# Ratio attention: the copy of the value sums out of PSUM moved from VectorE to ScalarE

## Chip, cores and metric
One core of a Trainium2 chip runs the whole program: a transformer block with two kinds of attention, in float32 with some bfloat16 operands. The metric is the device time in microseconds, taken as the median of the runs. The profile is of one execution.

## What is computed
The block normalises x (4096 tokens of 256 channels), runs a "ratio attention" with 16 heads of 16 channels, and then two layers of window attention and a gated MLP. The change lies in the ratio attention alone:

```python
q = jax.nn.elu(q) + 1
k = jax.nn.elu(k) + 1
rot_q = apply_rope(q)
rot_k = apply_rope(k)
attn_num = jnp.einsum('bhid,bhjd->bhij', rot_q, rot_k)
attn_denom = jnp.einsum('bhid,bhjd->bhij', q, k)
attn_weights = attn_num / attn_denom
out = jnp.einsum('bhij,bhjd->bhid', attn_weights, v)
```

There is no softmax: a weight is one score divided by another, and the weighted values are summed over all 4096 keys.

## The kernel before
The function `ratio_attention` works in bodies: 16 heads times 8 chunks of 512 queries are 128 bodies, and each engine runs the same hardware loop over them with its own written order, held together by semaphores. A body covers 4096 keys in 32 tiles of 128 keys. Two tiles are a unit (16 units), four tiles a quad (8 quads).

For a unit, TensorE (PE) makes the denominators of two tiles in one half of `ps_d` (L541; two halves alternate). ScalarE (ACT) takes the reciprocal square root of both from PSUM into a slot of `y` (L609, "the root"). The square of it is the reciprocal of the denominator: GpSimd (POOL) squares 11 of the 16 units (L523), ACT squares units 1, 4, 7, 10 and 13 (L617), each one root later than its own. For a tile, PE makes the numerators in one of three banks `ps_n` (L547), and VectorE (DVE) multiplies them by the squared root into `wt` (L645, "the product"). For a quad, PE multiplies four tiles of `wt` by the values and adds into `ps_o` (L554, "the values"; they are float32 and appear as 8 matmuls).

PE's order is written out by hand. In quad k it issues numerator, denominators of unit 2k+3, two numerators, denominators of unit 2k+4, numerator, and then the values of the quad before. So quad 0 issues the denominators of units 3 and 4 and then the last values of the body before; quad 1 those of units 5 and 6 and then, with a fresh sum, the first values of this body. A denominator of unit u waits until the root of unit u-2 has emptied its half of `ps_d`.

Between the last values of the old sum (end of quad 0) and the first of the new (end of quad 1), `ps_o` must be copied to `osb` in SBUF: `copy_out(n)`. It waits for the count of value matmuls that quad 0 completes (`av_done`), and for the store of the sum before (`out_stored`). Before the change DVE does it, in front of its product of tile 5 (`COPY_AT = 5`), and once more behind the loop. PE waits for it (`out_copied`) before the values of quad 1. SP waits for the same count and issues four stores of 16 rows (L489). In every sixteenth body POOL also stages the values of the next two heads into `v_pair` (L530), for which PE waits at the same place.

Of the kernel before, what the change touches and what calls it, by code (L numbers as in the profile page):

```python
# [6 lines left out]
ACT = mybir.ActivationFunctionType  # L7
# [19 lines left out]
BODIES = H * NC  # L27
TILES = NB
UNITS = TILES // 2
YRING = 8  # L30
WRING = 8
NRING = 3
AHEAD = 3
GROUPS = 4
QUADS = TILES // GROUPS
COPY_AT = 5
STAGE_AT = 5
ACT_SQ = (1, 4, 7, 10, 13)
POOL_SQ = tuple(u for u in range(UNITS) if u not in ACT_SQ)
# [14 lines left out]
ONE = 1  # L54
# [373 lines left out]
def ratio_attention(nc, a, v_all, parts, groups_out):  # L428
# [3 lines left out]
    with ExitStack() as t:  # L432
        def sb(name, shape, dt=F32):
            return t.enter_context(nc.sbuf_tensor(name, shape, dt))

        def sem(name):
            return t.enter_context(nc.semaphore(name))
# [8 lines left out]
        osb = sb("osb", [P, CH])  # L446
        ps_d = t.enter_context(nc.psum_tensor("ps_d", [P, 2, 2, CH], F32))
        ps_n = t.enter_context(nc.psum_tensor("ps_n", [P, NRING, CH], F32))
        ps_o = t.enter_context(nc.psum_tensor("ps_o", [P, CH], F32))
# [5 lines left out]
        w_ready, av_done = sem("w_ready"), sem("av_done")  # L455
        out_copied, v_staged, out_stored = sem("out_copied"), sem("v_staged"), sem("out_stored")
# [13 lines left out]
        def sq_wait(eng, n, u):  # L470
            if u in POOL_SQ:
                eng.wait_ge(sq_pool, n * len(POOL_SQ) + POOL_SQ.index(u) + 1)
            else:
                eng.wait_ge(sq_act, n * len(ACT_SQ) + ACT_SQ.index(u) + 1)

        @block.sync
        def _(sp):
            def load_head(row, at):
                for (dst, f, qk, order) in ((qf, 0, 0, QPART), (kf, 0, 1, KPART), (qr, 1, 0, QPART), (kr, 1, 1, KPART)):
                    for g, part in enumerate(order):  # L480
                        rows = parts[part][2 * (2 * f + qk):2 * (2 * f + qk) + 2].rearrange("m p n -> (m p) n")
                        sp.dma_start(dst[g * E:(g + 1) * E, ds(at, N)], rows[ds(row, E), :]).then_inc(head_loaded, 16)

            def store(m, row, par, col):

                sp.wait_ge(out_copied, m + 2)
                for g in range(GROUPS):
                    at = (2 * g + par) * E
                    sp.dma_start(groups_out[g, ds(row, E), ds(col, CH)], osb[at:at + E, :]).then_inc(out_stored, 16)  # L489

            def head(h, par, load_next):
                row, nxt = sp.snap(h * E), sp.snap(h * E + E)
                if load_next:

                    sp.wait_ge(num_done, h * (NC * TILES) + 1)
                    sp.wait_ge(head_loaded, h * (16 * LOADS) + 16 * LOADS)
                    load_head(nxt, (1 - par) * N)
                else:

                    sp.wait_ge(head_loaded, 16 * LOADS * H)  # L500
                    sp.sem_inc(head_loaded, 16 * LOADS)
                with sp.Fori(0, NC) as ic:
                    store(h * NC + ic, row, par, sp.snap(ic * CH))

            load_head(0, 0)
            with sp.Fori(0, H // 2 - 1) as h2:
                for par in range(2):
                    head(h2 * 2 + par, par, True)
            with sp.Fori(H // 2 - 1, H // 2) as h2:
                for par in range(2):  # L510
                    head(h2 * 2 + par, par, par == 0)
            sp.wait_ge(out_stored, 16 * GROUPS * BODIES + STORED0)
# [87 lines left out]
        @block.scalar  # L600
        def _(act):
            act.preload_act_table(ACT.Abs_reciprocal_sqrt)
            act.sem_inc(rsqrt_done, RS0)

            def rsqrt(n, u):
                act.wait_ge(den_done, n * UNITS + (u + 1))

                act.wait_ge(w_ready, n * TILES + (2 * (u - YRING) + 2 + W0))
                nc.scalar.activation(y[:, u % YRING], ps_d[:, u % 2], ACT.Abs_reciprocal_sqrt).then_inc(rsqrt_done, 1)  # L609

            with act.Fori(0, BODIES) as n:
                for u in range(UNITS):
                    rsqrt(n, u)
                    q = u - 1
                    if q in ACT_SQ:
                        act.wait_ge(rsqrt_done, n * UNITS + (q + 1 + RS0))
                        nc.scalar.activation(y[:, q % YRING], y[:, q % YRING], ACT.Square).then_inc(sq_act, 1)  # L617

            act.wait_ge(rsqrt_done, BODIES * UNITS + RS0)
            act.sem_inc(rsqrt_done, AHEAD - 2)  # L620

        @block.vector
        def _(dve):
            dve.wait_ge(cleared, 2)
            dve.sem_inc(w_ready, W0)
            dve.sem_inc(av_done, AV0)
            dve.sem_inc(out_stored, STORED0)

            def copy_out(n):

                dve.wait_ge(av_done, n * TILES + WRING)
                dve.wait_ge(out_stored, n * (16 * GROUPS) + ONE)
                nc.vector.tensor_copy(osb[:], ps_o[:]).then_inc(out_copied, 1)

            with dve.Fori(0, BODIES) as n:
                for tile in range(TILES):
                    u = tile // 2
                    if tile == COPY_AT:
                        copy_out(n)
                    dve.wait_ge(num_done, n * TILES + (tile + 1))  # L640
                    if tile % 2 == 0:
                        sq_wait(dve, n, u)

                    dve.wait_ge(av_done, n * TILES + (tile + 1))
                    nc.vector.tensor_tensor(wt[:, tile % WRING, :], ps_n[:, tile % NRING, :],  # L645
                                            y[:, u % YRING, tile % 2, :], ALU.mult).then_inc(w_ready, 1)
            copy_out(BODIES)


def close_attention(nc, a, c, s, weights, xT, f0, groups_in):  # L650
# [873 lines left out]
def build(nc, a, out):  # L1524
    parts = [nc.dram_tensor(f"qk_part{n}", [4 * DH, P, N], BF16, kind="Internal").ap() for n in range(NPART)]
    groups = nc.dram_tensor("value_groups", [GROUPS, D, N], F32, kind="Internal").ap()
    with ExitStack() as ctx:
        stage = {"PROJECT": PROJECT, "CLOSE": CLOSE, "WINDOW": WINDOW, "MLP": MLP}
        stage = {k: {n: ctx.enter_context(nc.semaphore(f"{k.lower()}_{n}")) for n in names} for k, names in stage.items()}
        c = load_constants(nc, ctx, a, stage)  # L1530
        xT = ctx.enter_context(nc.sbuf_tensor("xT", [P, DH, N], F32))
        with ExitStack() as first:
            v_all = first.enter_context(nc.sbuf_tensor("v_all", [P, NB, D], F32))
            project_qkv(nc, a, c, stage["PROJECT"], xT, v_all, parts)
            ratio_attention(nc, a, v_all, parts, groups)
        f0 = ctx.enter_context(nc.sbuf_tensor("f0", [P, DH, FCOLS], F32))
        f1 = ctx.enter_context(nc.sbuf_tensor("f1", [P, DH, 1 + N], F32))
        weights = LayerWeights(nc, ctx, a, stage["WINDOW"], stage["MLP"])
        close_attention(nc, a, c, stage["CLOSE"], weights, xT, f0, groups)
        for layer in range(L):  # L1540
            window_attention(nc, a, c, stage["WINDOW"], weights, layer, f0, f1)
            gated_mlp(nc, c, stage["MLP"], weights, layer, f0, f1, xT, out)
# [60 lines left out]
```

## Time and profile before
| | us |
|---|---|
| median of 3 runs | 5087.77 |
| lowest and highest run | 5086.07, 5091.33 |
| the profiled execution, its own time | 5092.08 |
| its span, first to last instruction | 5090.0 |
| TensorE busy | 4770.4 |
| VectorE busy | 3764.7 |
| ScalarE busy | 3471.5 |
| GpSimd busy | 3102.0 |

The ratio attention's loop lies between about 326 and 3252 us of the span. An engine's busy time is read against the stretch in which it works, and a wait against who stands behind it; idle time of an engine that nobody waits for costs nothing. The end of a matmul in the trace is modelled, its start is recorded.

### The profile page before, as it was taken

To read this page: it belongs to the slowest core of one execution; us is meant where nothing else is said; L and a number is where in the kernel's file an instruction comes from. 1 tells how busy PE (TensorE), PEld (TensorE's weight loads), DVE (VectorE), ACT (ScalarE), POOL (GpSimd) and SP (SyncE) were. 2 spreads that over 40 slices of the span, in tenths; PEclk is the share of its full clock that TensorE was granted. 3 is DMA by queue.
4 is the path that set the end of the run, shared out by engine and by line. 5 is a ranking of instruction groups with operands and counts; after the bars stand their busy time and mean duration, and the time that the engine had idled before them with its cause. 6 is when DMAs were issued, how large, how long until landed. Compare 5 with 4: busy or idle time off the path is not lost. (4 is left out here: it accounts for less than half of the span.)

```text
span 5090.0 us, 103039 instructions
## 1 busy us (share of the span) xinstructions
PE 4770.4 (94%) x24966; PEld 2003.3 (39%) x24966; DVE 3764.7 (74%) x5602; ACT 3471.5 (68%) x4551; POOL 3102.0 (61%) x2038
## 2 busy tenths in 40 slices
PE   6759999999999999999999999769999898999899
PEld 3313333333333333333333333237776344777544
DVE  4748888888888888888888888656666225666432
ACT  3548888888888888888888888525555223555432
POOL 2359999999999999999999999522222102222110
PEclk9879999999999999999999999889999899999999
DMA  3450220122022022022102200230000000000000
GB/s 108 136 92 6 31 30 13 24 31 28 8 31 30 6 30 31 6 30 31 23 13 30 31 6 5 72 105 4 4 4 2 18 0 24 4 4 4 1 13 21
DMA packets 103330, 138.59 MB, mean 27 GB/s; under 512 B 41004, under 2 KB 76928, under 8 KB 97152
## 3 DMA queue, kind: packets, MB, share of 16 engines
q1 hardware_dynamic: 103296, 138.18, 13.4%
q8 instruction: 16, 0.26, 0.0%
q14 instruction: 18, 0.15, 0.0%
HBM read 91.97 MB, written 46.14 MB: 27 GB/s over the span
## 5 line engine op out<-in xcount | busy, mean ns | idle before, releaser
L523 POOL TENSOR_TENSOR y<-y 128x1024 f32<-128x1024 f32 x1408 | 2651.9, 1895 | 288.4 <-ACT y L609 262.1
L645 DVE TENSOR_TENSOR wt<-ps_n,y 128x512 f32<-128x512 f32 x4096 | 2542.5, 682 | 359.8 <-PE ps_n L547 313.0
L609 ACT ACTIVATE y<-ps_d 128x1024 f32<-128x1024 f32 x2048 | 2005.6, 1021 | 378.1 <-PE ps_d L541 370.2
L547 PE MATMUL ps_n<-qr,kr 96*128 x4096 | 1397.6, 382 | 0.0
L541 PE MATMUL ps_d<-qf,kf 96*128 (+1 forms) x4102 | 1225.1, 380 | 0.3 <-ACT y L609 0.3
L554 PE MATMUL ps_o<-wt,v_pair 128*32 128x512 f32 x8200 | 1092.9, 605 | 5.7 <-POOL v_pair L530 2.2
L547 PEld LDWEIGHTS ps_n<-qr,kr 96*128 x4096 | 395.6, 97 | 1294.7 <-issue 1041.3
L617 ACT ACTIVATE y<-y 128x1024 f32<-128x1024 f32 x640 | 673.5, 1052 | 0.0
L541 PEld LDWEIGHTS ps_d<-qf,kf 96*128 (+1 forms) x4102 | 399.8, 98 | 379.8 <-issue 51.0
L1130 ACT ACTIVATE wa_pr<-wa_sm,wa_mn 128x256 f32<-128x256 f32 x512 | 254.2, 497 | 323.7 <-DVE wa_mn L1213 323.7
L957 POOL TENSOR_TENSOR wa_u<-wa_u,wa_vs 128x256 f32<-128x256 f32 x64 | 46.7, 730 | 660.4 <-DVE wa_vs L1181 660.4
L1000 PE MATMUL wa_ps_p<-w_qkv_l,wa_hst 128*128 128x512 f32 x768 | 370.3, 619 | 14.5 <-POOL wa_hst L943 14.5
L1497 DVE SCALAR_TENSOR_TENSOR mlp_hm<-mlp_ps_a,b,mlp_ge 128x512 f32<-128x512 f32 x96 | 71.9, 749 | 324.0 <-PE mlp_ps_a L1385 316.0
L554 PEld LDWEIGHTS ps_o<-wt,v_pair 128*32 128x32 f32 x8200 | 161.3, 108 | 369.4 <-issue 264.4
L1458 ACT ACTIVATE mlp_ge<-mlp_ps_g,b 128x512 f32<-128x512 f32 x96 | 65.9, 687 | 342.4 <-PE mlp_ps_g L1385 342.4
L1041 PEld LDWEIGHTS wa_ps_ov<-wa_vv,wa_pT 128*128 128x128 f32 x2048 | 243.3, 192 | 30.8 <-issue 30.8
L1338 POOL TENSOR_TENSOR mlp_sqsum<-mlp_sq 128x512 f32<-128x512 f32 x16 | 20.3, 1267 | 376.4 <-ACT mlp_sq L1435 376.4
L1041 PE MATMUL wa_ps_ov<-wa_vv,wa_pT 128*128 (+1 forms) x2048 | 242.8, 272 | 1.1 <-issue 1.1
L1000 PEld LDWEIGHTS wa_ps_p<-w_qkv_l,wa_hst 128*128 128x128 f32 x768 | 137.9, 192 | 185.3 <-issue 185.3
L1385 PE MATMUL mlp_ps_g<-mlp_hn,w 128*128 128x512 f32 (+1 forms) x384 | 186.2, 608 | 7.5 <-DVE mlp_hn L1488 7.5
L1137 ACT ACTIVATE wa_pT<-wa_ps_t 128x1024 f32<-128x1024 f32 x128 | 131.1, 1024 | 88.2 <-PE wa_ps_t L1027 88.2
L1208 DVE TENSOR_TENSOR wa_sm<-wa_ps_sc,wa_masks 128x1024 f32<-128x1024 f32 x128 | 156.1, 1220 | 43.6 <-PE wa_ps_sc L1018 43.4
(145 smaller groups left out, 3982.4 us busy)
## 6 DMA issues: line engine op xcount, KB each, us to landing
qk_part<-p SPq DMA_DIRECT2D x24, 1024.0 KB, 4.5
value_groups<-osb SPq DMA_DIRECT2D x512, 32.0 KB, 1.6
og<-value_groups SPq DMA_DIRECT2D x32, 512.0 KB, 7.8
qf<-qk_part SPq DMA_DIRECT2D x96, 128.0 KB, 4.5
kf<-qk_part SPq DMA_DIRECT2D x96, 128.0 KB, 7.8
qr<-qk_part SPq DMA_DIRECT2D x96, 128.0 KB, 11.1
kr<-qk_part SPq DMA_DIRECT2D x96, 128.0 KB, 14.4
xn<-in_L_attn_x SPq DMA_DIRECT2D x8, 512.0 KB, 5.8
```

The source lines that it names most:

```text
L523: nc.gpsimd.tensor_tensor(y[:, r], y[:, r], y[:, r], ALU.mult).then_inc(sq_pool, 1)
L541: mm = nc.tensor.matmul(ps_d[:, u % 2, j, :], kf[:, ds(k_at + (2 * u + j) * P, P)], qf[:, ds(q_at, CH)], start=True, stop=True)
L547: nc.tensor.matmul(ps_n[:, tile % NRING, :], kr[:, ds(k_at + tile * P, P)], qr[:, ds(q_at, CH)], start=True, stop=True).then_inc(num_done, 1)
L554: nc.tensor.matmul(ps_o[32 * g:32 * g + 32, :], v_pair[:, tile, :], wt[:, tile % WRING, :], start=(quad == 0), stop=(quad == QUADS - 1)).t ...
L609: nc.scalar.activation(y[:, u % YRING], ps_d[:, u % 2], ACT.Abs_reciprocal_sqrt).then_inc(rsqrt_done, 1)
L617: nc.scalar.activation(y[:, q % YRING], y[:, q % YRING], ACT.Square).then_inc(sq_act, 1)
L645: nc.vector.tensor_tensor(wt[:, tile % WRING, :], ps_n[:, tile % NRING, :], y[:, u % YRING, tile % 2, :], ALU.mult).then_inc(w_ready, 1)
L1000: mm = nc.tensor.matmul(ps_p[:, n, :], hst[:, par, k, :], w[:, k, n * INNER:(n + 1) * INNER], start=(k == 0), stop=(k == DH - 1))
L1041: mm = nc.tensor.matmul(ps_o[:, h // 2, (h % 2) * FD:(h % 2 + 1) * FD], pT[:, g, r * 2 + xx, slot, :], vv[:, ds(at[slot] + h * FD, FD)], s ...
L1130: nc.scalar.activation(pr[:, g, hh, :], sm[:, g, hh, :], ACT.Exp, bias=mn[:, g, hh:hh + 1], scale=-1.0, accum_out=den[:, par, h:h + 1]).th ...
L1208: nc.vector.tensor_tensor(sm[:, g].rearrange("p (r x) n -> p r x n", r=2), ps_s[:].rearrange("p r (x n) -> p r x n", x=2), bcast(bcast(mas ...
L1385: return nc.tensor.matmul((ps_g if n else ps_a)[at:at + size, x % 2, :], w1[:, k, n * HID + lo:n * HID + lo + size], hn[:, par, k, :], sta ...
```

## The change
`copy_out` moves from DVE's program to ACT's, as an activation with the function Copy, with the same two waits. `COPY_AT` now counts units instead of tiles: the copy stands between the root of unit 3 and that of unit 4. The copy behind the loop moves to the end of ACT's program. Nothing else changes.

```diff
-COPY_AT = 5
+COPY_AT = 4
326.50:332.10 5.60, 5.60 (x17) 1.25 (x16) 2.67 (x4) 4.14 (x5) 5.04 (x3) 0.50 0.73 114 ACT
+            def copy_out(n):
+
+                act.wait_ge(av_done, n * TILES + WRING)
+                act.wait_ge(out_stored, n * (16 * GROUPS) + ONE)
+                nc.scalar.activation(osb[:], ps_o[:], ACT.Copy).then_inc(out_copied, 1)
+
             with act.Fori(0, BODIES) as n:
                 for u in range(UNITS):
+                    if u == COPY_AT:
+                        copy_out(n)
                     rsqrt(n, u)
...
             act.sem_inc(rsqrt_done, AHEAD - 2)
+            copy_out(BODIES)
326.50:332.10 5.60, 5.60 (x17) 1.25 (x16) 2.67 (x4) 4.14 (x5) 5.04 (x3) 0.50 0.73 114 DVE
-            def copy_out(n):
-
-                dve.wait_ge(av_done, n * TILES + WRING)
-                dve.wait_ge(out_stored, n * (16 * GROUPS) + ONE)
-                nc.vector.tensor_copy(osb[:], ps_o[:]).then_inc(out_copied, 1)
-
...
-                    if tile == COPY_AT:
-                        copy_out(n)
...
-            copy_out(BODIES)
```

## Rows read from the trace of the kernel before
**Rows 1.** The page's busy times: engine, us, share of the span, instructions.
```profile
PE 4770.4 (94%) x24966; PEld 2003.3 (39%) x24966; DVE 3764.7 (74%) x5602; ACT 3471.5 (68%) x4551; POOL 3102.0 (61%) x2038
```
**Rows 2.** Stretches (loop, body 52): us, busy PE, PEld, DVE, ACT, POOL, granted clock.
```profile
344.80:3266.50 2921.70, 2900.80 (x16311) 878.78 (x16308) 2596.45 (x4205) 2556.88 (x2673) 2644.89 (x1411) 1.00 0.15 22
1516.16:1538.96 22.80, 22.77 (x133) 6.91 (x129) 20.38 (x34) 20.10 (x23) 20.73 (x12) 1.00 0.02 6
```
**Rows 3.** Waits, loop: who, for whom, us in total, times, longest.
```profile
PEld ps_o L554 <- DVE osb L633: 59.7, 127, 0.7
...
PE ps_o L554 <- POOL v_pair L530: 2.2, 7, 0.3
```
**Rows 4.** Timeline of PE, quads 0 to 2 of body 52: start, us, what.
```profile
1517.69 0.38 PE L547 MATMUL ps_n<-qr,kr 96*128 x1
1518.01 1.06 PE L554 MATMUL ps_o<-wt,v_pair 128*32 128x512 f32 x8
1519.00 0.39 PE L547 MATMUL ps_n<-qr,kr 96*128 x1
1519.23 0.59 PE L541 MATMUL ps_d<-qf,kf 96*128 x2
...
1520.09 0.59 PE L541 MATMUL ps_d<-qf,kf 96*128 x2
1520.52 0.38 PE L547 MATMUL ps_n<-qr,kr 96*128 x1
1520.93 1.07 PE L554 MATMUL ps_o<-wt,v_pair 128*32 128x512 f32 x8
...
1523.02 0.60 PE L541 MATMUL ps_d<-qf,kf 96*128 x2
```
**Rows 5.** Timeline of ACT, body 52: roots 3 and 4, root 5, square 4, root 6.
```profile
1517.11 1.94 ACT L609 ACTIVATE y<-ps_d 128x1024 f32<-128x1024 f32 x2
...
1519.94 1.02 ACT L609 ACTIVATE y<-ps_d 128x1024 f32<-128x1024 f32 x1 [0.89 <-PE ps_d L541]
1520.86 1.05 ACT L617 ACTIVATE y<-y 128x1024 f32<-128x1024 f32 x1
1521.81 1.02 ACT L609 ACTIVATE y<-ps_d 128x1024 f32<-128x1024 f32 x1
```
**Rows 6.** Timeline of DVE, body 52: product of tile 4, then the copy.
```profile
1519.59 0.69 DVE L645 TENSOR_TENSOR wt<-ps_n,y 128x512 f32<-128x512 f32 x1 [0.35 <-PE ps_n L547]
1520.19 0.68 DVE L633 COPY osb<-ps_o 128x512 f32<-128x512 f32 x1
```
**Rows 7.** Timeline of PE and ACT, body 52: denominators 12, root 12, denominators 14.
```profile
1528.68 0.59 PE L541 MATMUL ps_d<-qf,kf 96*128 x2
...
1530.39 1.02 ACT L609 ACTIVATE y<-ps_d 128x1024 f32<-128x1024 f32 x1
...
1531.55 0.60 PE L541 MATMUL ps_d<-qf,kf 96*128 x2
```
**Rows 8.** Groups of ACT's instructions by form: busy us, mean ns, idle before.
```profile
L1458 ACT ACTIVATE mlp_ge<-mlp_ps_g,b 128x512 f32<-128x512 f32 x80 | 55.0, 687 | 295.7 <-PE mlp_ps_g L1385 295.7
L1121 ACT ACTIVATE wa_qT<-wa_ps_t 128x512 f32<-128x512 f32 x64 | 38.2, 598 | 54.3 <-PE wa_ps_t L1009 54.3
L1143 ACT ACTIVATE wa_oTb<-wa_ps_ov 128x512 f32<-128x512 f32 x64 | 37.9, 592 | 16.0 <-PE wa_ps_ov L1048 16.0
...
L1160 ACT ACT_TABLE_LOAD x2 | 2.6, 1283 | 10.2 <-PEq L852 7.6 <-PEq L653 2.6
```
**Rows 9.** Timeline of all engines, end of the loop: last values, last copy.
```profile
3250.21 1.06 PE L554 MATMUL ps_o<-wt,v_pair 128*32 128x512 f32 x8 [0.23 <-DVE wt L645]
3251.42 0.69 DVE L633 COPY osb<-ps_o 128x512 f32<-128x512 f32 x1 [1.27 <-PE ps_o L554]
```
**Rows 10.** Busy time by stretch, the loop's first 5.6 us; columns as before.
```profile
326.50:332.10 5.60, 5.60 (x17) 1.25 (x16) 2.67 (x4) 4.14 (x5) 5.04 (x3) 0.50 0.73 114
```
**Rows 11.** Timeline of PE, the first values in the loop.
```profile
330.25 1.94 PE L554 MATMUL ps_o<-wt,v_pair 128*32 128x512 f32 x8
```

## Prediction
> **What bounds the kernel now.** I read the busy shares first [rows 1]: TensorE (PE) 94%, and no other engine near it. Then the busy time by stretch [rows 2]: in the loop of the ratio attention PE is busy 2900.8 of 2921.7 us at a granted clock of 1.00 (the 2.4 GHz level), and 22.77 of 22.80 us in one body, while ScalarE (ACT), VectorE (DVE) and GpSimd (POOL) have 20 to 21 us of work in those 22.8. So a body is as long as PE's row of matmuls and what PE waits for. The reader should see there that ACT is idle for 2.7 us of a body: by sums, 0.6 us more fits.
>
> Sums don't decide, though; order does. The list of waits [rows 3] says that PE's value matmuls waited for the copy 59.7 us over 127 bodies, 0.47 us each. The order of PE's matmuls in one body [rows 4] shows how much of that is real: from the last numerator of a quad to its values it is 1518.01 - 1517.69 = 0.32 us without the copy and 1520.93 - 1520.52 = 0.41 us with it. So DVE's copy costs the path 0.09 us in a body; the rest of its 0.68 us disappears in time in which DVE waits for PE, 0.35 us ahead of a quad [rows 6].
>
> **Part 1: what is taken away.** 128 copies of 0.68 us in the loop and one behind it [rows 6]. They go off an engine that waits for PE anyway, so they are worth the 0.09 us of PE's wait and not 0.68. Even that isn't all to be had: the second denominator of quad 2 (unit 8, at 1523.02 [rows 4]) needs the root of unit 6, which ends at 1521.81 + 1.02 = 1522.83 [rows 5], and PE starts a denominator no sooner than 0.14 us after its root (unit 12's ends at 1530.39 + 1.02 = 1531.41, unit 14's denominator starts at 1531.55 [rows 7]). That is 1522.97, so PE could gain at most 1523.02 - 1522.97 = 0.05 us.
>
> **Part 2: what ACT now waits for.** So far ACT does the root of unit 3, and at once that of unit 4: two from 1517.11 to 1519.05 [rows 5], the second from 1519.05 - 1.02 = 1518.03. The new copy stands between them, and waits for the value matmuls that PE issues at the end of quad 0 and that end at 1518.01 + 1.06 = 1519.07 [rows 4]. While ACT stands there, the roots of units 4, 5 and 6 and the square of unit 4 are queued behind it, ready or not: unit 12's denominator ended at 1528.68 + 0.59 = 1529.27, but its root started only at 1530.39, behind the square that precedes it in the program [rows 7]. The steps, in the clock of body 52:
> - ACT starts a root 0.12 us after PE's denominator ends (1519.23 + 0.59 = 1519.82, root at 1519.94 [rows 4, 5]); with the same step the copy starts at 1519.19.
> - The copy on ACT: the same shape from PSUM takes 592 to 598 ns (L1143, L1121) [rows 8]; I take 0.60. The next instruction on ACT starts 0.10 us before the end of the one ahead (1519.94 + 1.02 = 1520.96 against 1520.86 [rows 5]). Root 4 thus starts at 1519.69 instead of 1518.03, 1.66 us late, and ends at 1520.71.
> - Who waits for root 4: PE's denominator of unit 6, which writes the same half of PSUM. It starts at 1520.09 [rows 4]; root 4 ended at 1519.05, and PE needs 0.14 us after it, so the slack is 0.90 us. A slip of 1.66 us exceeds it by 0.76: the denominator starts at 1520.85.
> - From there it is 1520.52 - 1520.09 = 0.43 us to the numerator and the undisturbed 0.32 us to the values [rows 4]: 1521.60 instead of 1520.93. As the wait for the copy falls away, the body grows by 0.67 us, not 0.76.
> - What is late next: root 5 at 1520.61, square 4 at 1521.53, root 6 at 1522.48 (the steps of 0.92 and 0.95 in [rows 5]), ending at 1523.50; unit 8's denominator may start at 1523.64. PE reaches it at 1521.60 + (1523.02 - 1520.93) = 1523.69. The slack is 0.05 us, so nothing is added there. POOL's squares wait for the same roots and slip by the same 0.67 us as PE, and so do DVE's products after them.
>
> PE has no idle time later in the body with which to catch up [rows 2], so the 0.67 us is added to each body. In 7 bodies (where the values of the next pair of heads are staged) PE already waits 0.3 us ahead of those values for POOL [rows 3]; that wait now runs beside the new one, and they cost 0.36. Sum: 121 x 0.67 + 7 x 0.36 = 84 us. The last copy, behind the loop, waits alone for PE [rows 9] and changes by 0.1 us. The stores that SP queues behind the copy can start some 1 us earlier in a body, and nobody waits for them: the only wait that the rows show ahead of a copy is that of the last one, for PE [rows 9].
>
> **Unknown costs and their bounds.** (a) From the end of the values to the copy's start no row shows ACT. DVE's own last copy started 0.15 us after them (3250.21 + 1.06 = 3251.27, 3251.42 [rows 9]), a product on DVE 0.20 us after its numerator (1519.00 + 0.39 = 1519.39, 1519.59 [rows 4, 6]), a root on ACT 0.12 us after its denominator. I take 0.12, as it is the same engine; the bounds are 0.07 (DVE's 0.15 less the 0.08 by which ACT is quicker) and 0.20. (b) The copy: 0.59 (L1143) to 0.69 us (L1458, with a bias operand) [rows 8]. (c) The overlap with the next root: 0.10 us, or none, as a copy in front of a root isn't in this trace. Together a body grows by 0.61 to 0.94 us, the whole by 121 x 0.61 + 7 x 0.30 = 76 to 121 x 0.94 + 7 x 0.63 = 118 us. A gain is excluded as long as the copy waits for quad 0's values: the wait alone, 1518.03 to 1519.19 = 1.16 us, is more than the slack of 0.90, even with a copy that costs nothing.
>
> A rule speaks against the change at another place. For the same 128 x 512 the rows have ACT at 0.60 us and DVE at 0.68 [rows 6, 8]. The Trainium skill, page "ScalarE: Activation LUTs", section "Rules for kernel authors", gives relu, max, min, add and mul to VectorE, as per element faster (up to about three times in bf16); carried over to this float32 copy out of PSUM, the rows don't agree. By the rule ACT's copy would cost at least DVE's 0.68, which is 0.08 us more in each body, 10 us in all, inside the range.
>
> The profiled execution has a span of 5090.0 us and a time of 5092.1; the sum is made on it, and it lies 4.3 us above the median of 5087.8. I add the 84 us to the median: 5171.8, taken as **5171 us**; 76 and 118 give 5164 and 5206.
>
> **Rivals.**
> 1. *Not slower: the copy's wait is over before ACT gets there.* If the count that it waits for were reached with the values of the quad before, the copy would run at 1518.03, and root 4 slips by the 0.50 us of the copy alone, less than its slack of 0.90. Then PE wins the 0.05 us a body, 6 us: 5081 us, and in no case more than 0.09 x 128 = 12 us: 5076. The point from which it decides: the copy must start by 1518.03 + 0.40. For it: the loop's trace doesn't show when DVE's copy was released, since it stood behind a product anyway. Against: the count in the code is the one after quad 0, and the last copy was released by PE [rows 9]. Chance 0.06.
> 2. *A copy between roots needs a function table.* A load takes 1283 ns [rows 8]; one for the copy and one for the root make root 4 later by 2.57 us in each body: 128 x 2.57 = 329 us more, about 5500 us. Against: the window attention has two loads in all (L1160), though its copies (L1121, L1143) mix with other functions [rows 8]. Chance 0.03.
> 3. *PE's longer pause lowers its clock.* The granted clock was 1.00 through the loop, though PE's waits for the copy were up to 0.7 us [rows 2, 3]. At the 1.2 GHz level (granted clock 0.50 [rows 10]) eight value matmuls took 1.94 us instead of 1.06 [rows 4, 11], 1.83 times as long. A tenth of the loop at that level is 292 x 0.83 = 242 us more, about 5413 us. The new pause is 0.76 us in 23.5. Chance 0.03.
> 4. *ACT doesn't catch up*, and root 6 holds PE again in quad 2, where the slack is 0.05 us. If each step of ACT is 0.1 us dearer, 13 to 38 us come on top: up to 5209. Against: ACT is idle for 0.89 us before root 5 [rows 5], and again later in the body. Chance 0.04.
>
> **How the numbers follow.** The forecast has 0.84, and its bounds 5164 to 5206 hold nearly all of it; I take 5158 to 5208: 3 us for rows read to 0.01 us (0.02 a body) and 3 for the spread of the runs of before below, and part of rival 4 above. That leaves out rivals 1 to 3 and a little more, under 0.2. About 0.2% (10 us) can be told from no change: rival 1 lies mostly within it, so faster 0.02, same 0.04, slower 0.94.
>
> **What would show it.** Step by step: ACT idle about 1 us ahead of a copy of 0.60 us, released by PE's values; root 4 some 0.5 us after the copy's start; PE's denominator of unit 6 newly waiting for a root (L609), about 0.76 us in each of 128 bodies; no wait of PE for the copy; a body of 23.47 us; the granted clock still 1.00; more idle time ahead of DVE's products. The prediction is wrong if PE doesn't wait for ACT at unit 6, or if a body comes out shorter than 22.8 us.

## The result and the profile after

The changed kernel takes 5178.31 us (median; 5176.16 to 5183.72) against 5087.04 us beside it: a ratio of 1.0179, with a 95% interval of 1.0162 to 1.0197. It is slower by 91 us, where 84 was forecast and 76 to 118 were the bounds. (In the diff of the change above, the two lines that begin with 326.50:332.10 are a row of the profile, that of [rows 10], and no code: what follows the first is ACT's program, what follows the second is DVE's.)

The stretches of the changed kernel, the loop from 344.8 us on and body 51 (columns as in [rows 2]):
```profile
344.80:3350.00 3005.20, 2908.49 (x16288) 876.88 (x16280) 2537.80 (x4070) 2613.68 (x2796) 2639.95 (x1407) 1.00 0.14 21
1526.03:1549.59 23.56, 22.87 (x133) 6.91 (x129) 19.96 (x33) 20.57 (x24) 20.72 (x12) 1.00 0.02 6
```
A body takes 23.56 us instead of 22.80. ACT has 0.47 us more work in it and DVE 0.42 less, neither of them near 23.56, and the granted clock is still 1.00 in both stretches. (PE's busy time counts matmuls that overlap, so a part of its pause lies under the recorded end of the matmul before.)

The waits in the loop of the changed kernel, columns as in [rows 3]:
```profile
ACT osb L615 <- PE ps_o L554: 148.7, 128, 1.2
PE ps_d L541 <- ACT y L609: 88.5, 128, 0.7
```
The wait of PE's values for the copy, the first of [rows 3], is gone. Two new ones stand in its place, one after the other: ACT waits for the value matmuls ahead of its copy, 148.7 / 128 = 1.16 us each, and PE's denominators wait for the root, 88.5 / 128 = 0.69 us each, in all 128 bodies.

PE's order in body 51 of the changed kernel, which answers to [rows 4]:
```profile
1527.87 1.06 PE L554 MATMUL ps_o<-wt,v_pair 128*32 128x512 f32 x8
1528.87 0.39 PE L547 MATMUL ps_n<-qr,kr 96*128 x1
1529.10 0.59 PE L541 MATMUL ps_d<-qf,kf 96*128 x2
1529.53 0.59 PE L547 MATMUL ps_n<-qr,kr 96*128 x2
1530.81 0.60 PE L541 MATMUL ps_d<-qf,kf 96*128 x2 [0.69 <-ACT y L609]
1531.25 0.38 PE L547 MATMUL ps_n<-qr,kr 96*128 x1
1531.56 1.06 PE L554 MATMUL ps_o<-wt,v_pair 128*32 128x512 f32 x8
1532.56 0.39 PE L547 MATMUL ps_n<-qr,kr 96*128 x1
```
And ACT's in the same stretch, which answers to [rows 5]: first root 3, the copy and root 4; then, in a second view, roots 4 and 5 in one row, square 4 and root 6:
```profile
1526.98 1.02 ACT L609 ACTIVATE y<-ps_d 128x1024 f32<-128x1024 f32 x1
1529.16 0.60 ACT L615 ACTIVATE osb<-ps_o 128x512 f32<-128x512 f32 x1 [1.16 <-PE ps_o L554]
...
1529.66 1.02 ACT L609 ACTIVATE y<-ps_d 128x1024 f32<-128x1024 f32 x1
```
```profile
1529.66 1.93 ACT L609 ACTIVATE y<-ps_d 128x1024 f32<-128x1024 f32 x2
1531.46 1.07 ACT L625 ACTIVATE y<-y 128x1024 f32<-128x1024 f32 x1
1532.41 1.03 ACT L609 ACTIVATE y<-ps_d 128x1024 f32<-128x1024 f32 x1
```
The reader can follow the chain by hand. The values end at 1527.87 + 1.06 = 1528.93; the copy starts at 1529.16; root 4 at 1529.66, 0.10 us before the copy's end; it ends at 1530.68; the denominator of unit 6 starts at 1530.81. In PE's own step it would have come 0.43 us after the numerators of 1529.53 (as in quad 0), at 1529.96: it is 0.85 us late. Root 4 itself starts 1.76 us late: behind root 3 it would have come at 1526.98 + 0.92 = 1527.90. From there to the values it is 0.75 us again.

The loop accounts for all of it. From its first numerator, here in PE's timeline of the kernel before,
```profile
326.70 0.63 PE L547 MATMUL ps_n<-qr,kr 96*128 x1
```
to the start of its last values [rows 9] it was 3250.21 - 326.70 = 2923.5 us, and it is 3340.26 - 323.37 = 3016.9 in PE's timeline of the changed kernel:
```profile
323.37 0.63 PE L547 MATMUL ps_n<-qr,kr 96*128 x1
...
3340.26 1.06 PE L554 MATMUL ps_o<-wt,v_pair 128*32 128x512 f32 x8 [0.23 <-DVE wt L646]
```
That is 93.4 us more. The two profiled spans differ by 5175.2 - 5090.0 = 85.2 us, since in this execution the stages ahead of and behind the loop were 3.3 and 4.9 us shorter, which the change doesn't touch.

### The profile page after: what moved, and what is told of

Same layout as the page of the kernel before. It is cut to its first block and busy times, and to the rows that moved or that the text cites. A ratio compares the mean times of both kernels' runs of the same rounds, so it can differ in the third digit from the quotient of the medians.

```text
span 5175.2 us, 103039 instructions
## 1 busy us (share of the span) xinstructions
PE 4772.6 (92%) x24966; PEld 1999.6 (39%) x24966; DVE 3710.6 (72%) x5473; ACT 3533.1 (68%) x4680; POOL 3100.6 (60%) x2038
```

## Experiments

The theory: the whole cost is that root 4 slips past its slack of 0.90 us, through a wait and a copy that stand in front of it in ACT's order. Rival A: a copy costs ACT's time wherever it stands. Rival B: ACT's reading of the value sums slows the work beside it. A body's length below is read from the starts of the copies of 10 or 11 successive bodies in each profile.

| kernel | us, median | ratio to before, 95% interval | body, us |
|---|---|---|---|
| before | 5088 | | 22.80 |
| changed | 5178 | 1.0162 to 1.0197 | 23.55 |
| copy alone on ACT, no wait | 5088.4 | 0.9990 to 1.0009 | 22.80 |
| wait alone on ACT, no copy | 5133.1 | 1.0070 to 1.0101 | 23.14 |
| changed, copied twice | 5244.2 | 1.0292 to 1.0324 | 24.05 |
| ACT copies ahead of root 5 | 5081.8 | 0.9978 to 0.9997 | 22.75 |
| changed, waits swapped | 5178.1 | 1.0164 to 1.0192 | 23.53 |
| DVE copies a tile earlier | 5098.5 | 1.0013 to 1.0032 | 22.90 |
| before, other squares on ACT | 5080.5 | 0.9975 to 0.9994 | 22.75 |
| ACT ahead of root 5, other squares | 5063.1 | 0.9941 to 0.9969 | 22.65 |

**The copy alone.** The kernel before, with a copy of a spare buffer on ACT ahead of root 4:
```diff
                 for u in range(UNITS):
+                    if u == 4:
+                        nc.scalar.activation(spare[:, 1], spare[:, 0], ACT.Copy)
                     rsqrt(n, u)
```


> The kernel before, DVE still copies the value sums; ACT makes one more copy of 128 x 512 float32, SBUF to SBUF of a spare buffer, ahead of root 4 and without any wait. Its time is ACT's work alone. Theory: root 4 slips by 0.50 to 0.55 us, less than its slack of 0.90, PE doesn't wait: no change, 5087. Rival A (ACT's work is what costs): 128 x 0.50 to 0.55 = 64 to 70 us, 5151 to 5157.

ACT's order in one of its bodies (roots 3 and 4 around the copy, then root 5):
```profile
1512.76 1.02 ACT L612 ACTIVATE y<-ps_d 128x1024 f32<-128x1024 f32 x1
1513.68 0.62 ACT L617 ACTIVATE spare<-spare 128x512 f32<-128x512 f32 x1
1514.20 1.01 ACT L612 ACTIVATE y<-ps_d 128x1024 f32<-128x1024 f32 x1
1515.59 1.02 ACT L612 ACTIVATE y<-ps_d 128x1024 f32<-128x1024 f32 x1 [0.37 <-PE ps_d L543]
```
Root 4 slips by 1514.20 - 1513.68 = 0.52 us, and ACT's idle time ahead of root 5 shrinks from 0.89 to 0.37 us by just as much. The body is as long as before: ACT's work as such costs nothing here, where it fits into the slack. Rival A falls.

**The wait alone.** The kernel before; ACT only waits for quad 0's values:
```diff
                 for u in range(UNITS):
+                    if u == 4:
+                        act.wait_ge(av_done, n * TILES + WRING)
                     rsqrt(n, u)
```


> The kernel before, DVE still copies; ACT only waits for the value matmuls of quad 0 ahead of root 4, and copies nothing. Theory: root 4 starts at about 1519.39 instead of 1518.03, 1.36 us late with a slack of 0.90, PE waits 0.46 us at unit 6's denominator; as the wait for DVE's copy disappears in it, the body grows by 0.36 us: 46 us, about 5133. Rival A (ACT's work is what costs): no change, 5087.

5133.1 us, as expected. ACT's roots 3 and 4, and then PE's denominators of unit 6, in one body of it:
```profile
1506.91 1.02 ACT L609 ACTIVATE y<-ps_d 128x1024 f32<-128x1024 f32 x1
1509.16 1.02 ACT L609 ACTIVATE y<-ps_d 128x1024 f32<-128x1024 f32 x1 [1.23 <-DVE wt L647]
```
```profile
1507.80 1.06 PE L554 MATMUL ps_o<-wt,v_pair 128*32 128x512 f32 x8
...
1510.33 0.60 PE L541 MATMUL ps_d<-qf,kf 96*128 x2 [0.27 <-ACT y L609]
```
Root 4 ends at 1510.18 and unit 6's denominator starts 0.15 us later. The name of the releaser (DVE) in the second row is the trace's guess among several counts; the product that it names was long done, and the root starts 0.30 us after the values end (1508.86). So the wait is enough for about half of the loss, 45 us, with no copying by ACT at all.

**Two copies.** The changed kernel, copying first into a spare buffer:
```diff
+                nc.scalar.activation(spare[:, 0], ps_o[:], ACT.Copy)
                 nc.scalar.activation(osb[:], ps_o[:], ACT.Copy).then_inc(out_copied, 1)
```


> The changed kernel with the copy made twice in front of root 4, first into a spare buffer, then into its own. Theory (past the slack every nanosecond in front of root 4 is on the path): 0.50 us more in each body (0.60 less the overlap of 0.10), 128 x 0.50 = 64 us above the changed kernel, 5242; body 24.06 us. Rival (PE's wait has another end than root 4, so that the copy's length is partly covered): less than half of that, below 5210.

5244.2 us and 24.05 us a body: 0.50 more, as expected. A copy of the same size (there from SBUF) cost nothing in the first experiment; it costs 66 us here, where the slack is used up.
```profile
1509.02 0.60 ACT L616 ACTIVATE spare<-ps_o 128x512 f32<-128x512 f32 x1 [1.16 <-PE ps_o L555]
1509.51 0.59 ACT L617 ACTIVATE osb<-ps_o 128x512 f32<-128x512 f32 x1
1509.99 1.95 ACT L610 ACTIVATE y<-ps_d 128x1024 f32<-128x1024 f32 x2
```
The copies move what follows by 0.49 and 0.48 us.

**One unit later.** The changed kernel with one number changed:
```diff
-COPY_AT = 4
+COPY_AT = 5
```


> ACT copies as in the changed kernel, but one unit later, ahead of the root of unit 5. Theory (the slip of root 4 past its slack is the whole cost): in the clock of body 52 of the kernel before, the copy starts at 1519.30 (1519.07 plus the 0.23 us that the changed kernel showed), ends at 1519.90, and root 5 may start at 1519.80; its denominator lets it start at 1519.94 anyway. Root 4 runs at 1518.03 as before, PE doesn't wait for it, nor for the copy. Body 22.74 us, 0.05 us below before: about 5080 us. Rival A (a copy costs ACT's time wherever it stands): 128 x 0.50 = 64 us above before, 5151. Rival B (ACT's reading of PSUM slows the matmuls or products beside it): a body near that of the changed kernel, 23.5 us.

5081.8 us, faster than before by 0.03 to 0.22%, and 22.75 us a body. ACT's roots 3 and 4, the copy and root 5:
```profile
1510.43 1.94 ACT L609 ACTIVATE y<-ps_d 128x1024 f32<-128x1024 f32 x2
1512.61 0.60 ACT L615 ACTIVATE osb<-ps_o 128x512 f32<-128x512 f32 x1 [0.25 <-PE ps_o L554]
1513.26 1.02 ACT L609 ACTIVATE y<-ps_d 128x1024 f32<-128x1024 f32 x1
1514.18 1.05 ACT L625 ACTIVATE y<-y 128x1024 f32<-128x1024 f32 x1
1515.12 1.02 ACT L609 ACTIVATE y<-ps_d 128x1024 f32<-128x1024 f32 x1
```
Root 4 runs right behind root 3 as before the change; the copy waits 0.25 us instead of 1.16 and fits into the time in which ACT would have waited for unit 5's denominators anyway. PE's numerators and unit 8's denominators in quad 2 of the same body:
```profile
1515.81 0.59 PE L547 MATMUL ps_n<-qr,kr 96*128 x2
1516.28 0.60 PE L541 MATMUL ps_d<-qf,kf 96*128 x2
```
Root 6 ends at 1515.12 + 1.02 = 1516.14, and the denominators start 0.14 us later, 0.47 us after the numerators instead of 0.43: here root 6 holds PE by 0.04 us. The same instruction with the same two waits thus loses 91 us at one place and wins 7 at the next. Rival B falls as well: ACT reads the same sums here, and as in the changed kernel 0.23 us after the values' recorded end.

**The waits swapped.** In the changed kernel's `copy_out`:
```diff
-                act.wait_ge(av_done, n * TILES + WRING)
                 act.wait_ge(out_stored, n * (16 * GROUPS) + ONE)
+                act.wait_ge(av_done, n * TILES + WRING)
```


> The changed kernel with the order of the copy's two waits swapped, so that the count of value matmuls is the one that the copy instruction itself carries, and no register operation of ACT comes between that count and the copy. In the changed kernel the copy starts 0.23 us after the values' recorded end in the loop, and 0.15 us behind the loop, where the waits are constants. If the prediction's error of 0.09 us a body is this step, the copy now starts 0.08 us earlier, and root 4, unit 6's denominator and the body with it: body 23.48 us, 10 us below the changed kernel, about 5168. Rival (the error is in the wait for PSUM or in the semaphore itself): no change, 5178.

5178.1 us, no change in the time that the runs could tell; a body is 0.02 us shorter. PE's values and ACT's copy in one body:
```profile
1550.82 1.06 PE L554 MATMUL ps_o<-wt,v_pair 128*32 128x512 f32 x8
```
```profile
1552.09 0.60 ACT L615 ACTIVATE osb<-ps_o 128x512 f32<-128x512 f32 x1 [1.14 <-PE ps_o L554]
```
The copy starts 0.21 us after the values (1551.88) instead of 0.23. But in the trace's records the copy still carries the wait for the store's count, and the values' count still stands in an instruction ahead of it, so the edit didn't move that wait as it was meant to, and the rival isn't shown by it either. What that instruction adds to the step is read from the records below, at step (a).

**DVE a tile earlier.** Can the wait for DVE's copy be saved without ACT? The kernel before, with `COPY_AT = 4` (a tile):
```diff
-COPY_AT = 5
+COPY_AT = 4
```


> The kernel before, DVE copies, one tile earlier: ahead of the product of tile 4 instead of tile 5. Theory: the copy starts when quad 0's values end, some 1519.25, ends at 1519.93, and PE's values of quad 1 (1520.83 at the earliest) don't wait for it; the products of tiles 4 to 7 come no later than before. What is left is unit 8's denominator, which waits for root 6: 0.05 us less in a body, 22.74 us, about 5080. Rival (DVE's products, 0.2 to 0.3 us later for tile 4, hold PE's next numerators): same or slower than before, 5087 or above.

It was slower, 5098.5 us: the rival held. PE's quad 1 and DVE's copy and product of tile 4:
```profile
1520.84 0.59 PE L547 MATMUL ps_n<-qr,kr 96*128 x2
1521.27 0.59 PE L541 MATMUL ps_d<-qf,kf 96*128 x2
1521.91 0.38 PE L547 MATMUL ps_n<-qr,kr 96*128 x1
1522.22 1.06 PE L554 MATMUL ps_o<-wt,v_pair 128*32 128x512 f32 x8
```
```profile
1520.49 0.69 DVE L633 COPY osb<-ps_o 128x512 f32<-128x512 f32 x1
1521.10 0.68 DVE L645 TENSOR_TENSOR wt<-ps_n,y 128x512 f32<-128x512 f32 x1
```
The numerator of tile 7 comes 0.64 us after the denominators instead of 0.43: it writes the bank that the product of tile 4 empties, and that product now ends only at 1521.78, 0.13 us ahead of it. I had looked at when the products are needed by the values, and not at when they free a bank. So the copy's place in DVE's order cost 0.09 us a body, and the place ahead of it 0.64 - 0.43 = 0.21; the body grew by 0.10.

**Other squares on ACT.** Units 1, 5, 7, 11 and 13 instead of 1, 4, 7, 10 and 13, in the kernel before and with ACT's copy ahead of root 5:
```diff
-STAGE_AT = 5
-ACT_SQ = (1, 4, 7, 10, 13)
+STAGE_AT = 4
+ACT_SQ = (1, 5, 7, 11, 13)
```


> The kernel before, DVE copies at its old place, with ACT's squares at units 1, 5, 7, 11 and 13. It takes the part of the squares from the version above. Theory: root 12 no longer holds PE (0.05 us), while the wait for DVE's copy (0.09 us) stays: body 22.75 us, 6 us below before, 5081. Rival (POOL late): 5087 or above.

> ACT copies ahead of root 5, and ACT squares units 1, 5, 7, 11 and 13 instead of 1, 4, 7, 10 and 13, so that a square of ACT always stands ahead of the root of an odd unit, whose slack is about 0.9 us, and not of units 6 and 12 (POOL stages the values ahead of its square of unit 4). Theory: PE's waits for the copy (0.09 us), for root 6 and for root 12 (0.05 us) all fall away: body 22.65 us, 18 us below before, about 5069. Rival (POOL's three squares in a row, units 2 to 4 and 8 to 10, come too late for DVE's products): no gain over a copy ahead of root 5 alone, 5080 or above.

5080.5 and 5063.1 us, bodies of 22.75 and 22.65: both bodies as expected, and the second time 6 us below the 5069. With both edits PE waits for no root and no copy in a body. The version with both is faster than the kernel before by 24 us (0.3 to 0.6%) and than the changed one by 115 us; by its bodies (128 x 0.15) the gain is 19 us. The profiled run took 5070.4 us, and where the 5 us above those 19 come from the loop doesn't show. ACT's order in it (roots 3 and 4, copy, roots 5 and 6, square 5, roots 7 and 8):
```profile
1504.85 1.94 ACT L609 ACTIVATE y<-ps_d 128x1024 f32<-128x1024 f32 x2
1507.03 0.60 ACT L615 ACTIVATE osb<-ps_o 128x512 f32<-128x512 f32 x1 [0.25 <-PE ps_o L554]
1507.67 1.94 ACT L609 ACTIVATE y<-ps_d 128x1024 f32<-128x1024 f32 x2
1509.50 1.06 ACT L625 ACTIVATE y<-y 128x1024 f32<-128x1024 f32 x1
1510.50 1.94 ACT L609 ACTIVATE y<-ps_d 128x1024 f32<-128x1024 f32 x2
```

## Why the prediction held, and which step missed

- *What bounds the kernel* held: ACT kept 3 us of idle time in a body and the kernel still became slower, by one wait of PE.
- *Part 1* held: DVE's copy of 0.68 us was worth 0.09 us to PE, of which 0.05 could be had. ACT's copy ahead of root 5 shows it: the wait for the copy is gone, the body is 0.05 us shorter, and root 6 holds unit 8's denominator, 0.14 us after its end, just as worked out.
- *Part 2, step (a), from the values' end to the copy*, missed: 0.23 us against the 0.12 taken, outside its upper bound of 0.20. The 0.12 came from the denominators, and the value matmuls followed by ACT had no row. Behind the loop the copy starts 3341.47 - 3341.32 = 0.15 us after them, as DVE's did [rows 9]. The traces' records of the sequencers (wait and register instructions, which the views here leave out) show what lies between, as medians of all bodies. In the loop of the changed kernel the count of value matmuls is awaited by a register instruction ahead of the copy; it starts 143 ns after the values' recorded end, and the copy 83 ns after it: 226 ns. Behind the loop the copy carries this wait itself: 145 ns. A root has such an instruction too, but it starts 35 ns after the denominators' recorded end, and the root 80 ns later: 115 ns. With the waits swapped another kind of wait instruction stands ahead of the copy by 62 ns, behind the loop as well, and the copy starts 205 ns after the values at both places. Where DVE copies a tile earlier, it starts 241 ns after them in the loop and 145 behind it. So DVE's 0.15 us was the right row for the value matmuls, and the 0.08 us of the instruction between wait and copy had to be added to it. Why the recorded end, which is modelled, lies further ahead for the values than for the denominators stays open.
- *The other terms* held: the copy 0.60 us, the overlap with root 4 0.10, root to denominator 0.13 to 0.14, denominator to values 0.75. PE's delay was 0.85 us, 0.09 above the forecast of 0.76, and the body 23.56 us instead of 23.47. Over 128 bodies the missed step is some 12 us. The medians differ by 91 us, only 7 more than the forecast of 84. In the profiled execution the loop grew by 93.4 us and the stages around it were 3.3 + 4.9 = 8.2 us shorter, so it is in part luck that the total came out so close.
- *The 7 staged bodies* held: the wait for POOL, the second row of [rows 3], is listed no more, and their copies stand 23.56 us apart as all others do (23.08 before the change).
- *The rivals.* The copy was not released earlier (ACT waits 1.16 us in each body); the loads of function tables are as many as before, 38 in the whole trace, and none is in the loop (those nearest to it are at L602, ahead of it, and L749, behind it); the granted clock from 344.8 us on stayed at 1.00; ACT caught up, with square 4 and root 6 in the steps worked out, and nothing was added in quad 2.
- *The rule of the Trainium skill* ("ScalarE: Activation LUTs", section "Rules for kernel authors"), carried over to this copy, would have had ACT slower than DVE's 0.68 us. The trace doesn't agree for float32 out of PSUM: 597 to 598 ns in all 129 copies. It didn't matter for the time; where the copy stood did.

The rows for the copy and the loads in the changed kernel, from the end of the loop, from the line's own view and from the groups by form:
```profile
3341.47 0.60 ACT L615 ACTIVATE osb<-ps_o 128x512 f32<-128x512 f32 x1 [5.20 <-PE ps_o L554]
```
```profile
L615 ACT ACTIVATE osb<-ps_o x129: 597/597/598, 327.8 to 3341.5; 128x512 f32<-128x512 f32 x129
```
```profile
L1160 ACT ACT_TABLE_LOAD x2 | 2.6, 1283 | 10.2 <-PEq L852 7.6 <-PEq L653 2.6
...
L602 ACT ACT_TABLE_LOAD x1 | 1.3, 1283 | 11.3 <-PEq L173 11.3
```

## What to carry to other kernels

Before an instruction with a wait is moved to an engine with idle time, put three numbers beside each other: when its wait ends, when the work behind it is ready, and how much that work may slip before the engine that sets the time waits for it. Here that slack was 0.90 us against a slip of 1.76 us; one place later the same wait was 0.25 us long and lay in idle time that was there anyway. Then ask the same of the buffers that the moved work frees: a tile earlier on DVE was slower, as a bank of PSUM came free too late.

## What was not expected

One small wait was hidden behind another. The copy ahead of root 5 alone shortens the body by 0.05 us, the other squares alone by 0.05, both together by 0.15. In the kernel before PE waits about 0.1 us for DVE's copy and 0.04 for root 12. The copy ahead of root 5 removes the first, but then root 6 holds PE by 0.04 us, as the prediction had worked out; the other squares alone remove the wait for root 12, while that for DVE's copy stays. Only with both edits are all of them gone. And the copy on ACT starts 0.23 us after the recorded end of the float32 value matmuls, where a root starts 0.12 us after that of the bfloat16 denominators; in both cases the instruction that carries the wait starts about 0.08 us ahead, and the difference lies between the matmuls' recorded end and that instruction.
